# New rows' copies and one turned copy in eight to VectorE, the gather of new probabilities to GpSimd, in an attention kernel

## The chip, the cores and the metric

The kernel runs on one core of one Trainium2 chip. The metric is the device time of one execution in microseconds (us); the number given for a kernel is the median of its runs. The program is one launch made of three stages, one after the other: projection, attention, and output projection with three small adapter layers.

## What is computed

The reference is, cut to what matters here:

```python
# x: 64 sequences of 32 new tokens, 512 wide. 32 query heads, 8 key/value heads, D = 128
q, k, v = x @ Wq.T, x @ Wk.T, x @ Wv.T            # per head
q, k = rope(rmsnorm(q), pos), rope(rmsnorm(k), pos)   # pos = cached length + place in the sequence
k_all = concat([k_cache[block_table], k])         # 512 cached keys + 32 new ones
v_all = concat([v_cache[block_table], v])
scores = where(valid, q @ k_all.T * SCALE, -1e30) # 4 query heads share a key head
o = softmax(scores) @ v_all
x = x + o @ Wo.T
x = x + base1(x) + lora1(x); x = x + lora2(x); x = x + base3(x) + lora3(x)
```

All in float32. Matrix products that need the accuracy are made as three products of a high part and a low part (`hi*hi + lo*hi + hi*lo`), so each operand is first rounded by ScalarE (`...h`) and the rest is found by VectorE (`...l`).

## The kernel before

**Projection** (`project`). The 2048 token rows are 16 tiles of 128; x comes in 8 pieces of two tiles, the weights in chunks of 512 columns, each chunk with 4 parts of the inner dimension (`kt`). ScalarE rounds a whole x piece (L331) and each `kt` of the weights (L335), VectorE takes the rests (L395, L400), and TensorE makes 12 products per tile and chunk (L543). The first tile waits `kt` by `kt`, the second follows when the first is complete. The last chunk is the second half of the v projection: ScalarE copies each product to `vout` (L370) and SyncE stores it (L270). At its end ScalarE loads the table of Exp with a one-element Exp (L381), and SyncE waits until the last v rows have landed (L283). All engines meet at the end of a stage.

**Attention** (`attend`). A unit is one key head of one sequence: 64 sequences of 8 units. Two sequences (16 units, `PAIR`) are one pass of a loop, which each engine has on its own: the first pass is written out, 31 passes are a hardware loop, and what lags behind the last is written out again. For a unit u,

* ScalarE rounds keys and queries (L773, `split_high`), VectorE takes the rest (L821, `split_low`),
* TensorE makes the scores in PSUM banks 0 and 1 (L899 to L901). There is one such pair of banks, so the scores of u+1 wait for the masking of u,
* VectorE adds the mask, finds the row minimum and writes the result to `probs` (L832, `mask_scores`). Ahead of it stand five waits in one group,
* ScalarE takes Exp with the row sum (L781),
* TensorE turns the 512 cached columns by four transposes into bank 2 or 3 (L911), ScalarE copies them out to `probsT` (L788, `turned_out`), and TensorE multiplies with v (L932, `weigh`).

The 32 new columns are treated once for four units: VectorE gathers them in `probs_new` (L844) and inverts the four row sums (L847), both in `gather_new`; TensorE turns them in one transpose (L920); ScalarE copies the result out (L796, `new_turned_out`). After the eighth unit TensorE multiplies them with the new v (L945, `weigh_new`); VectorE then scales the output in two pieces (L855, `normalize`) and transposes it in two (L866, `turn_out`), and SyncE stores it (L686).

In each step n of its program TensorE takes scores of unit n, the turn of n-2, the turn of new columns of n-3, and `weigh` of n-3. VectorE takes, in this order, a piece of `normalize` or `turn_out` where one is due (steps 6, 7 and 1, 3 of each eight), the mask of n-3, `split_low` of n-1, and the gather for n-4 (steps 3 and 7). The back edge of VectorE's loop therefore lies between the mask of the thirteenth unit of a pass (number 12) and that of number 13.

GpSimd, for each sequence b (`gather`, L745), makes the mask (L742) once all units of b-2 are masked, then starts four indirect DMAs for the cached v rows (L736) once the last `weigh` of b-2 is over. v and mask have two buffers each. SyncE loads keys and queries of b+1 (L662 to L671), 16 pages of 128 KB each.

**Output** (`finish`) isn't touched.

## Time and profile before

| | us |
|---|---|
| median of 3 runs (2347.99 to 2350.35) | 2348.5 |
| the profiled execution | 2342.9 |
| its span, first to last instruction | 2341.0 |
| mean granted TensorE clock | 0.992 |
| TensorE busy | 2276.9 (97%) |
| TensorE weight load busy | 2016.9 (86%) |
| VectorE busy | 1587.8 (68%) |
| ScalarE busy | 1614.6 (69%) |
| GpSimd busy | 851.2 (36%) |

The span falls in three stages: projection to about 532 us, attention from there to about 1740 us, output to 2341 us. A busy TensorE in this table is not a TensorE at its peak: matmuls are pipelined and their ends are modelled, so the short waits of the attention stage show only in the distances between the starts of instructions.

### The profile page before, as it was taken

The numbers are of one execution on the slowest core, as the hardware profiler recorded it, in microseconds if no ns is written. First come the engines' busy times: TensorE is split into PE (matmuls) and PEld (weight loads), VectorE is DVE, ScalarE is ACT, GpSimd is POOL, SyncE is SP. The second block draws the span as 40 slices with busy tenths as digits, with TensorE's granted clock in tenths as the row PEclk, the third lists the DMA queues.
The fourth block names the chain that finished last, engine by engine and source line by source line (L and its number), as shares of the span: only waits on it lengthen the run. The fifth ranks groups of instructions, "written<-read, shape, count | busy, mean of one in ns | idle before, by whom it ended". The sixth has DMA issues, their size and how long they took to land. (4 is left out here: it accounts for less than half of the span.)

```text
span 2341.0 us, 52906 instructions
## 1 busy us (share of the span) xinstructions
PE 2276.9 (97%) x15264; PEld 2016.9 (86%) x15264; DVE 1587.8 (68%) x2845; ACT 1614.6 (69%) x4486; POOL 851.2 (36%) x819
## 2 busy tenths in 40 slices
PE   8999999998999999999999999999978999999998
PEld 7888888887998999999999999999975777777776
DVE  5799999955887888888888888888865222222222
ACT  4888888856887898888888988888865222222222
POOL 1233323313333343333333333343314444444443
PEclk9999999998999999999999999999989999999999
DMA  5344434448998888988889889898957333333332
GB/s 203 90 134 138 126 114 131 115 142 285 355 324 290 291 301 296 305 297 293 298 292 310 295 301 300 288 305 294 302 169 225 95 95 103 94 95 102 94 97 61
DMA packets 422142, 494.26 MB, mean 211 GB/s; under 512 B 39557, under 2 KB 342709, under 8 KB 419640
## 3 DMA queue, kind: packets, MB, share of 16 engines
q1 hardware_dynamic: 376312, 346.16, 45.7%
q0 software_dynamic: 45760, 147.31, 19.0%
q8 instruction: 25, 0.41, 0.1%
q14 instruction: 45, 0.37, 0.1%
HBM read 289.90 MB, written 88.08 MB: 161 GB/s over the span
## 5 line engine op out<-in xcount | busy, mean ns | idle before, releaser
L932 PE MATMUL banks<-a_v,a_probsT 128*128 128x128 f32 x4096 | 542.8, 276 | 0.0
L832 DVE CUSTOM_DVE_ANT_0 a_probs<-banks,a_mask 128x544 f32<-128x544 f32 x512 | 370.9, 724 | 190.1 <-PE banks L901 144.1
L932 PEld LDWEIGHTS banks<-a_v,a_probsT 128*128 128x128 f32 x4096 | 499.2, 192 | 0.2 <-DMA a_v<-in_v_rows,e_vrow 0.2
L781 ACT ACTIVATE a_probs<-a_probs,a_nmax 128x544 f32<-128x544 f32 x512 | 386.5, 755 | 24.6 <-DVE a_nmax L832 23.0
L736 POOL DMA_INDIRECT a_v<-in_v_rows,a_vrow_now x248 | 251.6, 1015 | 382.9 <-PE banks L932 324.3
L899 PE MATMUL banks<-a_kqhi 128*128 128x272 f32 x1024 | 338.6, 331 | 19.4 <-DVE a_nmax L832 7.6
L788 ACT COPY a_probsT<-banks 128x512 f32<-128x512 f32 x512 | 300.9, 588 | 80.4 <-PE banks L911 60.9
L911 PE MATMUL banks<-e_ident,a_probs 128*128 128x128 f32 x2048 | 308.5, 273 | 4.0 <-ACT a_probsT_new L796 4.0
L543 PE MATMUL banks<-p_wh,p_xh 128*128 128x512 f32 x768 | 299.8, 390 | 7.5 <-DVE p_wl L400 7.5
L1141 POOL DMA_INDIRECT f_down<-in_down,f_down_now x192 | 216.1, 1126 | 243.9 <-PE banks L1322 198.5
L543 PE MATMUL banks<-p_wh,p_xl 128*128 128x512 f32 x768 | 299.4, 390 | 0.0
L543 PE MATMUL banks<-p_wl,p_xh 128*128 128x512 f32 x768 | 299.2, 390 | 0.0
L901 PE MATMUL banks<-a_kqhi,a_kqlo 128*128 128x272 f32 x1024 | 297.7, 291 | 0.0
L900 PE MATMUL banks<-a_kqlo,a_kqhi 128*128 128x272 f32 x1024 | 296.7, 290 | 0.0
L742 POOL TENSOR_SCALAR a_mask<-e_key_pos,a_seqlen_now 128x544 f32<-128x544 f32 x62 | 156.2, 2519 | 350.6 <-DVE a_nmax L832 350.6
L308 POOL TENSOR_TENSOR p_rinv<-p_mean_sq,p_minus_half 128x8 f32<-128x8 f32 x80 | 134.7, 1684 | 351.9 <-DVE p_mean_sq L460 351.9
L1280 PE MATMUL banks<-f_woh,f_oh 128*128 128x512 f32 x512 | 227.1, 444 | 24.5 <-DVE f_wol L1248 22.7
L911 PEld LDWEIGHTS banks<-e_ident,a_probs 128*128 128x128 f32 x2048 | 244.2, 140 | 4.3 <-issue 4.2
L899 PEld LDWEIGHTS banks<-a_kqhi 128*128 128x128 f32 x1024 | 193.5, 189 | 45.5 <-issue 36.0
L1158 ACT CAST f_oh<-f_o_raw 128x512 fp32r<-128x512 f32 x128 | 79.7, 623 | 218.7 <-PE banks L1280 206.7
L350 ACT ACTIVATE p_xstage<-banks 128x128 f32<-128x128 f32 x640 | 174.9, 321 | 76.8 <-PE banks L543 75.4
L821 DVE TENSOR_TENSOR a_kqlo<-a_kqraw,a_kqhi 128x672 fp32r<-128x672 f32 x256 | 219.8, 859 | 8.5 <-ACT a_kqhi L773 8.5
(123 smaller groups left out, 4333.5 us busy)
## 6 DMA issues: line engine op xcount, KB each, us to landing
a_kqraw<-a_kcache SPq DMA_DIRECT2D x448, 128.0 KB
e_first_keys<-a_kcache SPq DMA_DIRECT2D x432, 128.0 KB
q_scratch<-p_xstage SPq DMA_DIRECT2D x128, 256.0 KB, 2.8
o_scratch<-a_oT SPq DMA_DIRECT2D x128, 256.0 KB, 5.1
f_o_raw<-o_scratch SPq DMA_DIRECT2D x128, 256.0 KB
e_first_keys<-q_scratch SPq DMA_DIRECT2D x32, 512.0 KB
a_kqraw<-q_scratch SPq DMA_DIRECT2D x32, 512.0 KB
p_wraw<-in_w_all SPq DMA_DIRECT2D x11, 1024.0 KB, 5.5
```

The lines of the kernel that those rows point to most:

```text
L543: last = pe.matmul(ps[:, n % BANKS, :], x_part[:, t // X_TILES, kt, cols], w_part[:, c, kt, :], start=(kt == 0 and x_part is xh and w_part ...
L736: pool.indirect_dma_start(v[:, par, j, :], None, a["v_rows"], bass.IndirectOffsetOnAxis(ap=rows[:, j:j + 1], axis=0)).then_inc(v_loaded[pa ...
L781: act.activation(probs[:, n % SLOTS, :], probs[:, n % SLOTS, :], ACT.Exp, bias=nmax[:, par:par + 1], scale=-1.0, accum_out=sums[:, n % SLO ...
L788: act.copy(probsT[:, par, :, :].rearrange("k j q -> k (j q)"), ps[:, turn_bank(n), :])\
L821: dve.tensor_tensor(kqlo[:, n % RING, :].rearrange("d (j s) -> d j s", s=PSIZE), kqraw[par][:, :, n % HK, :], kqhi[:, n % RING, :].bitcast ...
L832: dve.tensor_tensor_reduce(probs[:, n % SLOTS, :].rearrange("q (a k) -> q a k", a=2), ps[:, 0:2, 0:HALF_KEYS], mask[:, (n // HK) % 2, :].r ...
L899: pe.matmul(out, kqhi[:, slot, q_cols], kqhi[:, slot, keys], start=True, stop=False)
L900: pe.matmul(out, kqhi[:, slot, q_cols], kqlo[:, slot, keys], start=False, stop=False)
L901: last = pe.matmul(out, kqlo[:, slot, q_cols], kqhi[:, slot, keys], start=False, stop=True)
L911: last = pe.transpose(ps[:, turn_bank(n), P * j:P * j + P], probs[:, n % SLOTS, P * j:P * j + P], ident[:, :])
L932: last = pe.matmul(ps[:, OUT_BANK + n % HALF_HEADS, out_cols(half)], probsT[:, par, j, :], v[:, b_par, j, D * (n % HK):D * (n % HK) + D], ...
L1280: last = pe.matmul(ps[:, par, :], o_part[:, c % 2, h, :], w_part[:, QUARTER * c + h, :], start=(c == 0 and h == 0 and o_part is oh and w_p ...
```

## The change

* **Attention.** The gather of new probabilities goes to GpSimd (a new `gather_new(b, half)` there, in between the mask and the v fetches of the next sequence). VectorE keeps the reciprocals (`invert_sums`). The copy of the turned new columns (`new_turned_out`) goes from ScalarE to VectorE. The copy of the turned probabilities (`turned_out`) of unit 7 of each sequence goes from ScalarE to VectorE; the other seven stay.
* **Start of attention.** SyncE no longer waits for the stores of v at the end of the projection but ahead of the first load of new v; `vout` and `oT` share one buffer, so VectorE waits for these stores ahead of its first use of it. Exp's table is loaded 11 tiles earlier, between two copies of v. TensorE makes 8 products of the identity with itself that nobody reads ahead of the first scores, and 4, 4 and 3 after the first three.
* **Start of the projection.** x and weights of the first piece come, are rounded and are used `kt` by `kt`, for two tiles at a time. TensorE makes 16 products of zeros while it waits. GpSimd loads the constants only after the second x piece is rounded.

```diff
+def keep_warm(pe, out, tile, times):
+    for _ in range(times):
+        pe.matmul(out, tile, tile, start=True, stop=True)
 ...
-            def load_first_w():
+            def load_first():
                 for kt in range(KT):
+                    sp.dma_start(xstage[:, 0, kt, :], a["xT"][:, 0, kt, :]).then_inc(first_x_loaded[kt], 16)
                     sp.dma_start(wraw[:, 0, kt, :], a["w_all"][0][:, kt, :]).then_inc(first_w_loaded[kt], 16)
 ...
             over_pairs(sp, body)
-            for par in range(2):
-                sp.wait_ge(v_stored[par], 16 * V_UNITS // 2)
 
         @block.gpsimd
         def _(pool):
+            pool.wait_ge(x_hi_ready, KT + 1)
 ...
+                    if kind == LAST and n == TILES + TILES // 4:
+                        act.wait_ge(exponent_ready, 1)
+                        act.activation(warm[:, :], minus_half[:, 0:1], ACT.Exp)
 
             over_pairs(act, body)
-            act.wait_ge(exponent_ready, 1)
-            act.activation(warm[:, :], minus_half[:, 0:1], ACT.Exp)
 ...
+            pe.wait_ge(warm_ready, 1)
+            keep_warm(pe, ps[:, BANKS - 1, 0:P], by_sin[:, 0, :], 16)
+            for kt in range(KT):
+                pe.wait_ge(w_lo_ready, kt + 1)
+                for t in range(X_TILES):
+                    one_k(t, t, 0, kt)
 ...
+        BY_VECTOR = HK - 1
 ...
-        oT = sb("oT", [P, HALVES, HALF_HEADS * REP * SEQ])
+        oT = early.vout
 ...
+            def gather_new(b, half):
+                first = HALF_HEADS * half
+                wait_all(pool, pool_passed, (probs_ready, HK * b + HALF_HEADS * (half + 1)),
+                         (new_turned, HALVES * b + half - 1))
+                pool.tensor_copy(probs_new[:, half, :, :], probs[:, first:first + HALF_HEADS, CACHED:KEYS])\
+                    .then_inc(new_gathered, 1)
+
+            def prepare(i, par):
 ...
                 make_mask(par, seqlen_now[:, par:par + 1])
+                gather_new(pool.snap(b - 1), 0)
                 wait_all(pool, pool_passed, (mask_ready, b + 1), (pv_done, HK * (b - 1)))
                 fetch_values(par, vrow_now[:, par, :])
+                gather_new(pool.snap(b - 1), 1)
 ...
             def step(i, n):                                   # ScalarE
-                if (n - 6) % HALF_HEADS == HALF_HEADS - 1 and there(i, n - 6):
-                    new_turned_out(i, n - 6)
-                if there(i, n - 5):
+                if there(i, n - 5) and (n - 5) % HK != BY_VECTOR:
                     turned_out(i, n - 5)
 ...
             def step(i, n):                                   # VectorE
                 if there(i, n - 3):
                     mask_scores(i, n - 3)
+                if (n - 5) % HK == BY_VECTOR and there(i, n - 5):
+                    turned_out(i, n - 5)
+                if last_of_group(n - 6) and there(i, n - 6):
+                    new_turned_out(i, n - 6)
                 if there(i, n - 1):
                     split_low(i, n - 1)
                 if last_of_group(n - 4) and there(i, n - 4):
-                    gather_new(i, n - 4)
+                    invert_sums(i, n - 4)
 ...
             pe.wait_ge(early.ident_ready, 2)
+            keep_warm(pe, ps[:, turn_bank(1), 0:P], ident[:, :], 8)
 ...
+                if isinstance(i, int) and i == 0 and n < 3:
+                    keep_warm(pe, ps[:, turn_bank(1), 0:P], ident[:, :], 4 if n < 2 else 3)
```

## Rows read from the trace of the kernel before

**Rows 1.** Busy time by stretch: each engine's us (instructions), TensorE clock, DMA share, GB/s.

```profile
536.70:558.70 22.00, 16.50 (x101) 15.16 (x101) 10.64 (x23) 10.56 (x23) 9.79 (x11) 0.77 0.98 339
715.00:1730.00 1015.00, 1008.50 (x8894) 980.35 (x8893) 825.37 (x1758) 904.53 (x1867) 372.02 (x376) 1.00 0.88 293
```

**Rows 2.** Timeline, first 15 us: start, duration, engine, line, operation [idle before <-releaser].

```profile
7.48 0.77 PE L543 MATMUL banks<-p_wh,p_xh 128*128 128x512 f32 x1 [7.48 <-DVE p_wl L400]
11.36 1.05 ACT L331 CAST p_xh<-p_xstage 128x1024 fp32r<-128x1024 f32 x1 [1.24 <-DMA p_xstage<-in_xT]
12.44 1.23 DVE L395 TENSOR_TENSOR p_xl<-p_xstage,p_xh 128x1024 fp32r<-128x1024 f32 x1 [1.59 <-ACT p_xh L331]
14.77 0.39 PE L543 MATMUL banks<-p_wh,p_xh 128*128 128x512 f32 x1
```

**Rows 3.** Timeline where the projection ends and the attention begins.

```profile
526.94 5.77 SPq L270 DMA_DIRECT2D v_scratch<-p_vout  x3
...
531.77 0.59 ACT L370 COPY p_vout<-banks 128x512 f32<-128x512 f32 x1 [2.13 <-PE banks L543]
532.37 1.28 ACT L381 ACT_TABLE_LOAD   x1
533.66 0.20 ACT L381 ACTIVATE p_warm<-p_minus_half 128x1 f32<-128x1 f32 x1
534.86 0.30 SPq L708 DMA_DIRECT2D a_block_table<-in_block_table  x1
```

**Rows 4.** Timeline of ScalarE at the first keys of the second sequence.

```profile
558.65 0.75 ACT L773 CAST a_kqhi<-a_kqraw 128x672 fp32r<-128x672 f32 x1 [5.40 <-DMA a_kqraw<-in_k_cacheT]
```

**Rows 5.** Timeline of VectorE in one pass of the attention loop.

```profile
1246.54 0.21 DVE L844 COPY a_probs_new<-a_probs 128x128 f32<-128x128 f32 x1
1246.67 0.17 DVE L847 RECIPROCAL a_rsum<-a_sums 128x4 f32<-128x4 f32 x1
1247.52 0.72 DVE L832 CUSTOM_DVE_ANT_0 a_probs<-banks,a_mask 128x544 f32<-128x544 f32 x1 [0.68 <-PE banks L911]
...
1254.40 0.72 DVE L832 CUSTOM_DVE_ANT_0 a_probs<-banks,a_mask 128x544 f32<-128x544 f32 x1 [0.28 <-PE banks L911]
...
1261.75 0.72 DVE L832 CUSTOM_DVE_ANT_0 a_probs<-banks,a_mask 128x544 f32<-128x544 f32 x1 [0.27 <-PE banks L901]
...
1262.40 0.85 DVE L821 TENSOR_TENSOR a_kqlo<-e_first_keys,a_kqhi 128x672 fp32r<-128x672 f32 x1
1263.17 0.68 DVE L855 TENSOR_TENSOR a_o_out<-banks,a_rsum 128x512 f32<-128x512 f32 x1
1263.85 0.72 DVE L832 CUSTOM_DVE_ANT_0 a_probs<-banks,a_mask 128x544 f32<-128x544 f32 x1
```

**Rows 6.** Timeline of VectorE at unit 13 of the last pass, behind the loop.

```profile
1727.31 0.17 DVE L847 RECIPROCAL a_rsum<-a_sums 128x4 f32<-128x4 f32 x1
1727.85 0.72 DVE L832 CUSTOM_DVE_ANT_0 a_probs<-banks,a_mask 128x544 f32<-128x544 f32 x1 [0.37 <-PE banks L901]
```

**Rows 7.** Timeline: one sequence's v fetch; weight loads that need v; landing times, 1000 to 1700.

```profile
1260.71 1.01 POOL L736 DMA_INDIRECT a_v<-in_v_rows,a_vrow_now  x1 [5.23 <-PE banks L932]
...
1264.56 1.62 POOL L736 DMA_INDIRECT a_v<-in_v_rows,a_vrow_now  x1 [0.30 <-issue]
...
1262.52 0.75 ACT L781 ACTIVATE a_probs<-a_probs,a_nmax 128x544 f32<-128x544 f32 x1
...
1279.80 0.97 PEld L932 LDWEIGHTS banks<-a_v,a_probsT 128*128 128x128 f32 x8
...
DMA to landing us min/median/max: 4.8/6.8/8.3
```

**Rows 8.** A timeline row, two groups of instructions, one wait (us, times, longest), 745 to 1695.

```profile
534.97 0.50 DVE L815 TENSOR_SCALAR a_mask<-e_key_pos,e_seqlen 128x544 f32<-128x544 f32 x1 [31.85 <-PEq L110]
...
L742 POOL TENSOR_SCALAR a_mask<-e_key_pos,e_seqlen 128x544 f32<-128x544 f32 x1 | 2.1, 2112 | 0.1
L796 ACT COPY a_probsT_new<-banks 128x128 f32<-128x128 f32 x128 | 34.0, 266 | 28.3 <-PE banks L920 28.2
...
ACT a_probsT L788 <- PE banks L911: 46.1, 78, 0.8
```

More of the change, by code:

```diff
@@ L100, in __init__ @@
         self.ident = sb("ident", [P, P])
+        self.vout = sb("vout", [P, 2, CH])
+        self.v_stored = [ctx.enter_context(nc.semaphore(f"e_v_stored{par}")) for par in range(2)]
         self.kq_loaded = [ctx.enter_context(nc.semaphore(f"e_kq_loaded{par}")) for par in range(2)]
@@ L152, in project @@
         x_lo_ready = sem("x_lo_ready")
+        first_x_loaded = [sem(f"first_x_loaded{kt}") for kt in range(KT)]
         first_w_loaded = [sem(f"first_w_loaded{kt}") for kt in range(KT)]
@@ L162, in project @@
         v_copied = sem("v_copied")
[L163 removed]
+        v_stored = early.v_stored
+        warm_ready = sem("warm_ready")
         normalized = sem("normalized")
@@ L710, in _ @@
             load_keys(1, 1, 0, a["k_cacheT"])
+            for stored in early.v_stored:
+                sp.wait_ge(stored, 16 * TOKENS // P)
             load_new_v(0, 0)
@@ L760, in _ @@
             make_mask(1, seqlen[:, 1:2])
+            gather_new(0, 0)
             fetch_values(1, vrow[:, GATHERS:2 * GATHERS])
+            gather_new(0, 1)
             with pool.Fori(1, BATCH // 2) as i:
                 for par in range(2):
-                    gather(i, par)
+                    prepare(i, par)
+            for half in range(HALVES):
+                gather_new(BATCH - 1, half)
         @block.scalar
@@ L872, in step @@
             def step(i, n):
+                if isinstance(i, int) and i == 0 and n == HK:
+                    for stored in early.v_stored:
+                        dve.wait_ge(stored, 16 * TOKENS // P)
                 for lag, part in ((OUT_LAG, normalize), (TURN_LAG, turn_out)):
```

94 lines of the change are left out of this document (51 added, 43 removed).

## The prediction

> **What bounds the kernel now.** I read busy time by stretch first. In the attention loop TensorE is at full clock and shows next to no idle time, while VectorE is busy for 825 of 1015 us and ScalarE for 905 [rows 1]. That looks like TensorE's bound, and ScalarE next. The distances between starts say more. The masks of units 3 and 4 start at 1261.75 and 1263.85, 2.10 us apart, and here VectorE has no gap: mask 0.65 (to the next start), rest of the keys 0.77, scaling 0.68 [rows 5]. In the same 2.10 us TensorE's own work for a unit just fits. So a unit costs 2.10 at best, and VectorE may carry up to 0.68 beside mask and rest before it is late. The reader is to look for masks that come later than 2.10 after the one before, for these hold back the next scores (one pair of banks). One such place is the mask of unit 13: it starts 0.85 after the reciprocal before it [rows 5], but only 0.54 after it in the last pass, behind the loop, where TensorE is what it waits for [rows 6]. The back edge of VectorE's loop lies there, so this is time of VectorE's own on the path, 31 times. Another is the mask of unit 0, 0.28 late behind a transpose [rows 5].
>
> ScalarE is not on this path: it waits itself for TensorE's turns, 78 times for 46.1 us in 950 us of the loop [rows 8]. Taking copies from it shortens no chain that ends in the scores.
>
> Outside the loop there are three waits: the start (scores of nothing until 7.48), the seam between projection and attention (last copy of v ends 532.36, attention starts 534.86), and the second sequence's keys, for which ScalarE waits 5.40 us until 558.65 [rows 2 to 4].
>
> **The change part by part.**
>
> *Start of the projection.* TensorE starts at 7.48, at half clock for most of the first tile, and the third tile starts at 14.77. That tile needs the second x piece, which is complete at 12.44 + 1.23 = 13.67 [rows 2]: 1.1 us of spare. With `kt` by `kt` loading and two tiles per `kt` the first two tiles end earlier, and the x piece becomes the limit: gain 14.77 - 13.67 = 1.1. The products of zeros and the late constants lie beside waits. Ends: the piece lands later because four more loads stand before it in SyncE's queue (gain 0.3), or earlier because the constants no longer share the DMA engines (gain 2.0). I take **-1.1**.
>
> *Seam.* Three things end before 534.86: the table load and its Exp at 533.86, the last v store (issued last of three that end at 532.71) with its landing, and ScalarE's copy at 532.36 [rows 3]. After the change only the copy and the issue of the store are left, so the stage can end at about 532.7 plus what the meeting of the engines costs. If that meeting costs 1.0 (533.86 to 534.86, if ScalarE was last) the gain is 1.2; if the landing was last and the meeting costs little it is 2.0. I take the second, less 0.1: **-1.9**, since the store's landing must fall somewhere between 532.7 and 534.86. The moved table load stands in a gap of 2.13 us ahead of each v copy [rows 3], which hides its 1.28 + 0.20.
>
> *First sequence.* At the mean clock of 0.77 [rows 1] the first units are slow; the idle products may mend that. I cost it at nothing: in unit 8 everything waits for keys at 558.65, with DMA at 0.98 of its capacity in that stretch, and a faster first sequence only makes the wait of 5.40 longer [rows 1, 4]. These keys start with the stage, so they keep the 1.9. GpSimd's second v fetch now waits for the first gather, which leaves the keys more of the DMA: 0 to 1 us, not counted.
>
> *Loop, taken off VectorE:* the gather, 0.13 from its start to that of the reciprocal [rows 5], four times a pass. Where VectorE has spare time it is worth nothing. At unit 13 it stands ahead of the back edge, on the path: 31 x 0.13 = **-4.0**. Ends: 0, if the back edge is worked through beside the copy and not after it, and 31 x 0.31 = -9.6, if the whole difference between 0.85 and 0.54 goes.
>
> *Loop, put on VectorE:* the copy of unit 7 stands between the masks of units 1 and 2. It reads 128x512 from PSUM with one operand. The nearest rows: 0.50 for 544 elements with one operand from SBUF [rows 8], 0.68 for 512 from PSUM with two [rows 5]. With either end the chain is 0.65 + 0.50 + 0.77 = 1.92 to 0.65 + 0.68 + 0.77 = 2.10, which still fits. The two copies of new columns are a quarter as long (0.27 on ScalarE [rows 8]) and fit with ease: 0.65 + 0.27 + 0.77 = 1.69. The rest of the keys behind them is two units ahead of its use. TensorE multiplies with unit 7's copy only after the scores of unit 2 and two turns, when VectorE has long been at the mask of unit 2. So **0**; bound on the other side in rival C. The Trainium skill (VectorE: DVE Perf Modes, "The TRN2 errata") gives VectorE `120 + elements` cycles of 0.96 GHz for a copy out of PSUM, an estimate of 0.66 us, which lies within the range and changes nothing.
>
> *Loop, put on GpSimd:* two copies of 128x128 per sequence. Nearest rows: 2.11 for 128x544 [rows 8], a quarter of it 0.50; I take 0.5, with ends 0.2 and 0.7. The first one waits for Exp of unit 3 (ends about 1263.4) and stands ahead of the v fetch, which began at 1260.71 and now begins at about 1263.4 + 0.2 + 0.5 + 0.6 = 1264.7, 4.0 later. The fourth DMA moves from 1264.56 to 1268.6 and lands 6.8 (at most 8.3) later, at 1275.4 to 1276.9; TensorE needs it from 1279.80 [rows 7]. Hidden, with 2.9 us to spare. The fetch now lies over the next keys' loads instead of ahead of them, so landings grow; the keys had been just in time. TensorE wants the gathered rows 3 us later than they are ready.
>
> *End of attention:* the same chain by other engines, 0.
>
> Sum: -1.1 - 1.9 - 4.0 = **-7.0**. Profiled execution: 2342.9 - 7.0 = 2335.9. The runs' median lies 5.6 above it, so 2348.5 - 7.0 = **2341.5**.
>
> **Rivals.**
>
> *A. Only the ends gain.* The back edge doesn't start earlier, or VectorE's added waits eat the 0.13. For it: the gap ahead of mask 13 is put down to something other than VectorE in the row, so I know its place but not its parts. -3.0: 2345.5. Also the form in which the change doesn't do what it says: ScalarE, which it relieves, was not the limit.
>
> *B. v comes too late (slower).* The fetch's shift of 4.0 eats the slack if landing takes over 8.3 + 2.9 = 11.2 us for the last DMA. Against it: 8.3 was the longest. For it: DMA at 0.88 of its capacity [rows 1] and a full overlap with the keys. Half a microsecond too late in 62 sequences is +31 - 7 = +24: 2372.5.
>
> *C. VectorE becomes the bound (slower).* After a transpose the mask of unit 0 starts 0.28 late though TensorE was ready [rows 5]. If the copy of unit 7 brings such a gap, the interval is 0.65 + 0.68 + 0.77 + 0.24 = 2.34, and 62 x 0.24 = +15 comes on top: +8, 2356.5. It decides from 0.68 for copy and gap together on.
>
> *D. GpSimd's copy holds VectorE up (slower).* If VectorE's rest of the keys can't run while GpSimd's copy does, each sequence pays up to 0.5 where the two meet on the path: 62 x 0.5 = +31, 2372.5. By the times above the copies fall at about 1263.7 and 1272.2, beside scaling, transpose and mask, and not beside the rest of the keys (1262.40 to 1263.17 in that sequence) [rows 5].
> The Trainium skill (SBUF — State Buffer, "Who interferes with whom") says that a VectorE instruction with two SBUF inputs and a GpSimd one that reads SBUF exclude each other for a whole instruction, and whoever comes second waits. By that rule D can happen wherever the times shift.
>
> **How the numbers follow.** Forecast 0.50; A 0.22; C 0.14; B 0.08; D 0.06. The forecast's own range is 2336 to 2346 (loop part 0 to -9.6, start 0.3 to 2). The range over all reaches from 2336 to 2352, takes in A and half of C and leaves out B, D and the rest of C, about 0.2. A measurement can tell some 0.2%, 4.7 us. Faster by more: the forecast but for its weakest tenth, with a bit of A: 0.48. Within: the rest of these two and the small cases of B to D: 0.28. Slower by more: 0.24.
>
> **What would show it.** Third tile at about 13.7; stage start at about 533; the mask of unit 13 at 0.72 or less after the reciprocal's former place, a pass of the loop shorter by 0.13; VectorE's 128x512 copy at 0.5 to 0.68 and 2.10 between masks 1 and 2 of a sequence (C: more); no idle time before L932's weight loads that ends with a DMA (B: some); rows of the rest of the keys at 0.85 as before (D: longer). Wrong would be above all a change in the distance between masks at places that no edit touches: 0.05 us in each of 496 units is 25 us.

## The result, and the profile after

| | before | after |
|---|---|---|
| median of 11 runs, us | 2346.56 (2343.71 to 2356.86) | 2334.74 (2322.35 to 2340.1) |
| ratio, 95% interval | | 0.9941 [0.9927, 0.9956] |
| profiled execution, us | 2342.9 | 2338.92 |
| its span, us | 2341.0 | 2337.1 |
| mean granted TensorE clock | 0.992 | 0.993 |

The changed kernel is 0.6% faster, some 13.8 us (0.0059 x 2346.56; the medians differ by 11.8) where 7.0 were forecast, and its time lies below the stated range of 2336 to 2352. The runs of the changed kernel spread over 18 us, which is more than the whole gain, and its profiled execution is one of the slower ones. The experiments show where the gain comes from, and a part of the spread. Most of the gain doesn't come from where I put it.

The page of the kernel after, busy time of each engine: the work has moved as meant, ScalarE has 47.4 us less (1614.6 to 1567.2), VectorE 53.6 more.

```profile
PE 2280.3 (98%) x15334; PEld 2021.8 (87%) x15334; DVE 1641.4 (70%) x2913; ACT 1567.2 (67%) x4297; POOL 921.0 (39%) x947
```

Busy time by stretch of the kernel after, the two stretches of [rows 1]; columns are the stretch, its us, then PE, PEld, DVE, ACT, POOL (instructions), TensorE clock, DMA share, GB/s.

```profile
536.70:558.70 22.00, 17.41 (x117) 16.34 (x115) 9.89 (x22) 10.19 (x21) 8.82 (x9) 0.84 1.02 351
715.00:1730.00 1015.00, 1011.10 (x8930) 984.22 (x8931) 873.94 (x1819) 869.22 (x1711) 433.52 (x489) 1.00 0.88 293
```

In the loop TensorE runs 8930 instructions in the same 1015 us, 36 more than before. The DMA is as full as before in the loop (0.88), and no emptier in the first stretch (1.02 against 0.98).

**Start of the projection.** Timeline of the kernel after: start, duration, engine, line, operation [idle before <-releaser].

```profile
6.68 0.50 PE L544 MATMUL banks<-p_wh,p_xh 128*128 128x512 f32 x1 [0.37 <-DVE p_wl L410]
...
11.23 0.62 ACT L342 CAST p_wh<-p_wraw 128x512 fp32r<-128x512 f32 x1 [2.48 <-DMA p_wraw<-in_w_all]
12.55 1.05 ACT L345 CAST p_xh<-p_xstage 128x1024 fp32r<-128x1024 f32 x1 [0.71 <-DMA p_xstage<-in_xT]
...
14.91 0.50 PE L544 MATMUL banks<-p_wh,p_xh 128*128 128x512 f32 x1 [0.62 <-DVE p_xl L414]
```

TensorE starts 0.8 earlier than at [rows 2], but then the last part of the weights arrives late (ScalarE waits 2.48 for it), the second x piece is rounded at 12.55 and not at 11.36, and the third tile starts at 14.91, 0.14 later than before.

**Seam.** Timeline of the kernel after where the attention begins.

```profile
532.05 0.58 ACT L380 COPY e_vout<-banks 128x512 f32<-128x512 f32 x1 [2.13 <-PE banks L544]
533.39 0.30 SPq L732 DMA_DIRECT2D a_block_table<-in_block_table  x1
...
533.44 2.02 PE L88 MATMUL banks<-e_ident 128*128 128x128 f32 x16 [1.43 <-PEq L118]
```

From the last copy of v to the start of the stage it is 1.34, and was 3.09 at [rows 3]: 1.75 less.

**Loop.** Timeline of VectorE of the kernel after in one pass: masks of units 12 and 13, then 15, 0, 1 and 2.

```profile
1243.75 0.72 DVE L865 CUSTOM_DVE_ANT_0 a_probs<-banks,a_mask 128x544 f32<-128x544 f32 x1
...
1245.20 0.17 DVE L875 RECIPROCAL a_rsum<-a_sums 128x4 f32<-128x4 f32 x1
1246.18 0.72 DVE L865 CUSTOM_DVE_ANT_0 a_probs<-banks,a_mask 128x544 f32<-128x544 f32 x1 [0.82 <-PE banks L964]
...
1250.65 0.72 DVE L865 CUSTOM_DVE_ANT_0 a_probs<-banks,a_mask 128x544 f32<-128x544 f32 x1 [0.49 <-PE banks L954]
...
1252.99 0.72 DVE L865 CUSTOM_DVE_ANT_0 a_probs<-banks,a_mask 128x544 f32<-128x544 f32 x1 [0.22 <-PE banks L964]
...
1253.64 1.13 DVE L854 TENSOR_TENSOR a_kqlo<-e_first_keys,a_kqhi 128x672 fp32r<-128x672 f32 x1
...
1255.18 0.72 DVE L865 CUSTOM_DVE_ANT_0 a_probs<-banks,a_mask 128x544 f32<-128x544 f32 x1 [0.32 <-PE banks L954]
1255.83 0.69 DVE L884 COPY a_probsT<-banks 128x512 f32<-128x512 f32 x1
1256.43 0.85 DVE L854 TENSOR_TENSOR a_kqlo<-e_first_keys,a_kqhi 128x672 fp32r<-128x672 f32 x1
1257.37 0.72 DVE L865 CUSTOM_DVE_ANT_0 a_probs<-banks,a_mask 128x544 f32<-128x544 f32 x1
```

From mask 12 to mask 13 it is 2.43, as it was before (2.43 from 1245.09 to 1247.52, the mask of [rows 5]). The gather is gone, but the mask now comes 0.98 after the reciprocal where it came 0.85 after it. Mask 0 comes 2.34 after mask 15 (before: 2.40), a place that no step of mine touched. The copy of unit 7 (L884) takes 0.69, and 0.60 to the next start, and masks 1 and 2 are 2.19 apart, as before.

GpSimd's new copy and the v fetch behind it: timeline of GpSimd of the kernel after, and the landing times of L762 from 1000 to 1700.

```profile
1243.51 0.29 POOL L776 COPY a_probs_new<-a_probs 128x128 f32<-128x128 f32 x1 [5.64 <-ACT a_probs L821]
1244.38 1.01 POOL L762 DMA_INDIRECT a_v<-in_v_rows,a_vrow_now  x1 [0.58 <-issue]
...
DMA to landing us min/median/max: 4.6/7.4/9.3
```

The copy takes 0.29, and v lands in at most 9.3 us instead of 8.3 [rows 7]. TensorE doesn't wait for v in the loop.

**What ScalarE waits for** in the loop, 745 to 1695, kernel before and then kernel after (us in total, times, longest).

```profile
ACT a_probsT L788 <- PE banks L911: 46.1, 78, 0.8
ACT a_probsT_new L796 <- PE banks L920: 22.2, 98, 0.3
ACT a_probs L781 <- DVE a_nmax L832: 15.8, 76, 0.2
ACT a_kqhi L773 <- DMA a_kqraw<-a_kcache: 1.3, 2, 1.1
```

```profile
ACT a_probsT L830 <- PE banks L964: 61.0, 104, 1.0
ACT a_probs L821 <- DVE a_nmax L865: 46.8, 129, 0.6
```

The last row of before has no counterpart after: ScalarE no longer waits for keys in the loop at all. With 1.3 us it looks like nothing, and I had read past it. It is what the experiments turned on.

### The profile page after: what moved, and what is told of

Its sections match the earlier page's. It is cut to its first block and busy times, and to the rows that moved or that the text cites. A ratio compares the mean times of both kernels' runs of the same rounds, so it can differ in the third digit from the quotient of the medians.

```text
span 2337.1 us, 53149 instructions
## 1 busy us (share of the span) xinstructions
PE 2280.3 (98%) x15334; PEld 2021.8 (87%) x15334; DVE 1641.4 (70%) x2913; ACT 1567.2 (67%) x4297; POOL 921.0 (39%) x947
## 5 line engine op out<-in xcount | busy, mean ns | idle before, releaser
L830 ACT COPY a_probsT<-banks 128x512 f32<-128x512 f32 x448 | 262.2, 585 | 112.7 <-PE banks L964 84.1
L762 POOL DMA_INDIRECT a_v<-in_v_rows,a_vrow_now x248 | 293.9, 1185 | 98.1 <-issue 98.1
L776 POOL COPY a_probs_new<-a_probs 128x128 f32<-128x128 f32 x128 | 37.2, 290 | 556.9 <-ACT a_probs L821 556.9
L854 DVE TENSOR_TENSOR a_kqlo<-e_first_keys,a_kqhi 128x672 fp32r<-128x672 f32 x256 | 226.6, 885 | 0.3 <-ACT a_kqhi L813 0.2
```

What stands on the lines that cost most here:

```text
L762: pool.indirect_dma_start(v[:, par, j, :], None, a["v_rows"], bass.IndirectOffsetOnAxis(ap=rows[:, j:j + 1], axis=0)).then_inc(v_loaded[pa ...
L830: act.copy(probsT[:, par, :, :].rearrange("k j q -> k (j q)"), ps[:, turn_bank(n), :])\
L854: dve.tensor_tensor(kqlo[:, n % RING, :].rearrange("d (j s) -> d j s", s=PSIZE), kqraw[par][:, :, n % HK, :], kqhi[:, n % RING, :].bitcast ...
```

## The experiments

Eleven new kernels ran, and the changed kernel once more (after_again). "Ratio" is to the kernel before, with its 95% interval. It is not the quotient of the two medians, and with four runs the two can differ by a few us: for v_later the ratio says 13 us, the medians say 9.8. "Keys, loop" is what ScalarE waits for keys from 745 to 1695, "keys, second sequence" the same from 530 to 570, and "keys, unit 70" the longest wait between 570 and 745; all three from the view of waits of the one profiled execution. "Stage to unit 8" is the time from SyncE's first issue in the attention (534.86 at [rows 3]) to the first score of unit 8. "96 to 480" is the time from the first score of unit 96 to that of unit 480, both read from the starts of TensorE's scores. The changed kernel, in the profile shown above, has 28.15 and 881.80.

| kernel | median, us | ratio | stage to unit 8 | keys, second sequence | keys, unit 70 | keys, loop | 96 to 480 |
|---|---|---|---|---|---|---|---|
| before | 2347.8 to 2349.4 | 1 | 26.57 | 5.4 | 6.7 | 1.3 | 886.93 |
| start_only | 2348.86 | 1.0002 [0.9992, 1.0011] | 29.07 | 6.6 | 6.4 | 8.3 | 891.33 |
| seam_only | 2345.67 | 0.9992 [0.9983, 1.0001] | 27.18 | 3.6 | 6.9 | 8.4 | 891.50 |
| attention_only | 2331.45 | 0.9937 [0.9915, 0.9959] | 23.05 | 0.3 | 6.1 | none | 881.65 |
| after_again | 2338.02 | 0.9942 [0.9921, 0.9963] | 28.80 | 3.7 | 9.0 | none | 881.85 |
| gather_only | 2331.11 | 0.9929 [0.9912, 0.9945] | 22.29 | 0.3 | none | none | 885.96 |
| copies_only | 2348.33 | 0.9999 [0.9989, 1.0009] | 27.48 | 6.3 | 6.6 | 20.1 | 892.73 |
| v_later | 2338.92 | 0.9945 [0.9924, 0.9966] | 22.93 | none | 9.1 | none | 886.37 |
| no_idle_products | 2328.84 | 0.9908 [0.9891, 0.9924] | 22.69 | none | 10.6 | none | 881.69 |
| attention_edge | 2329.38 | 0.9924 [0.9907, 0.9941] | 22.66 | 0.2 | none | none | 881.90 |
| new_copies_only | 2351.85 | 1.0011 [1.0001, 1.0021] | 26.14 | 5.1 | 6.4 | 19.8 | 892.23 |
| late_switch | 2321.16 | 0.9889 [0.9872, 0.9905] | 21.98 | none | 0.8 | none | 882.03 |
| late_switch_edge | 2322.18 | 0.9891 [0.9874, 0.9907] | 21.98 | none | 0.6 | none | 882.05 |

Each kernel has one profile, so the wait at unit 70 is not to be read as a property of a kernel in this table except where the text says so.

### Which part makes the gain

Three kernels each make one part of the change: start_only the loads, rounding and products of the first piece; seam_only what lies between projection and attention with the idle products; attention_only the work that moves between ScalarE, VectorE and GpSimd. The fourth is the changed kernel once more, beside them.

> Only the start of the projection is changed (first piece of x and weights by kt, products of zeros, late constants); seam and attention stay as before. My prediction's term: -1.1 us, third tile at 13.7 instead of 14.77. Rival, from the one profile of the changed kernel (third tile at 14.91): the loads are spread over more queue entries, the last weight part lands at about 11.2, and the term is 0 in some executions and up to -2 in others, so the third tile lies anywhere from 12.7 to 15.

> Only the seam is changed (waits for the v stores moved, Exp's table earlier, vout and oT shared, idle products around the first scores). My prediction: -1.9 us, kept to the end. Rival: the stage starts 1.5 us earlier but the second sequence's keys don't land earlier, because the loads are bound by the DMA engines, so the eighth unit starts at the same time and the total is 0. A second rival: the clock is warm in the first sequence and through the key waits, and that is worth more than 2 us in the median.

> Only the attention loop is changed (gather by GpSimd, new rows' copies and every eighth turned copy by VectorE). My prediction: -4.0 us, all of it at the mask of unit 13. Rival, from the profile of the changed kernel: nothing at unit 13, but 0.05 at unit 0, 0.07 at unit 8 and 0.05 at unit 12 of each pass, 31 x 0.17 = -5 us. Second rival for the rest of the measured -12: the later fetch of v lets the key loads of the first eight sequences land earlier, and the stall at the ninth sequence (7 us before) shrinks; then this kernel alone shows -8 or more.

> The changed kernel itself once more, for a second trace. If its parts are additive, its time is before plus the three others' differences. If the runs' spread (2322 to 2340) comes from the waits for keys at sequences 2 and 9 and from the first loads, the starts of units 0 to 16 and 64 to 80 differ from the first trace by several us while the 24 passes from unit 96 to 480 take 881.8 us as in the first.

Measured: 1.0002, 0.9992, 0.9937 and 0.9942. The attention part alone makes the whole gain of the change. What start and seam bring is at the edge of what the runs can tell (0.9992 is 1.9 us, with an interval from -4.0 to +0.2), so for these two I read all fourteen profiles (before, the changed kernel and the twelve of this table). The last copy of v starts between 531.77 and 533.45 in the eight with the former start (median 532.7) and between 530.61 and 532.28 in the six with the new one (median 531.9): 0.8 earlier, with a scatter larger than that, and the profile of before is the earliest of its eight. From that copy to the start of the stage it is 3.09 to 3.11 in all eight with the former seam, and 1.34 or 1.35 in all six with the new one.

Waits of ScalarE for keys in the loop, in the profile of start_only, whose attention is that of before, line for line:

```profile
ACT a_kqhi L795 <- DMA a_kqraw<-a_kcache: 8.3, 6, 2.2
```

The same attention waits 8.3 us here, 8.4 in seam_only, and 1.3 in the profile of before, and from unit 96 to 480 it takes 891.33, 891.50 and 886.93. So the profiled execution of before was one with little of this wait. Its time was 5.6 below the median of the runs; the prediction noted that and carried it over as a constant.

### Which step of the attention part

gather_only moves the gather to GpSimd and nothing else; copies_only moves the two kinds of copies from ScalarE to VectorE and leaves the gather on VectorE.

```diff
 # gather_only, GpSimd; VectorE keeps the reciprocals only
+                gather_new(pool.snap(b - 1), 0)
                 wait_all(pool, pool_passed, (mask_ready, b + 1), (pv_done, HK * (b - 1)))
                 fetch_values(par, vrow_now[:, par, :])
+                gather_new(pool.snap(b - 1), 1)
 # copies_only, VectorE; the same two go from ScalarE
+                if (n - 5) % HK == BY_VECTOR and there(i, n - 5):
+                    turned_out(i, n - 5)
+                if last_of_group(n - 6) and there(i, n - 6):
+                    new_turned_out(i, n - 6)
```

> Of the attention change only the gather by GpSimd (with the later v fetch that comes with it); the copies stay on ScalarE. Theory: what VectorE loses here gives the 0.05 each at units 8 and 12 (a pass of 36.75 to 36.85 instead of 36.93), and the later fetch takes away the waits for keys: no ScalarE wait for keys in the loop (1.3 to 8.4 us in the three traces without the later fetch), unit 8 starts about 22 us after the stage start instead of 26.6. Together -10 to -15 us. Rival: the relief of ScalarE does it, then this kernel is at -3 at most.

> Of the attention change only the copies to VectorE; the gather stays on VectorE, v is fetched as before. Theory: the keys are as late as before (several us of ScalarE waits in the loop, unit 8 as before), passes of 36.9; total 0, and slower by some us if VectorE with gather and copies is over 2.10 at one place. Rival: ScalarE's relief (0.59 + 2 x 0.27 per sequence) was what counted, then this kernel alone shows -8 or more.

Measured: 0.9929 for the gather, 0.9999 for the copies. But the gather leaves every distance between units in a pass as it was: the pass is 36.9 in both, and at unit 13 the median distance is 2.44 in both. It shortens nothing on VectorE. What it does is in GpSimd's queue: the v fetch stands behind the gather there and starts later.

The copies do the opposite. They shorten the pass (below) by about 0.18, and the time from 96 to 480 still grows. Waits of ScalarE in the loop of copies_only:

```profile
ACT a_kqhi L774 <- DMA a_kqraw<-a_kcache: 20.1, 15, 3.0
```

### The v fetch by itself

v_later moves no work. It is the kernel before with one more condition ahead of GpSimd's v fetch, the one that the gather had brought along: Exp of the fourth unit of the sequence before.

```diff
-                wait_all(pool, pool_passed, (mask_ready, b + 1), (pv_done, HK * (b - 1)))
+                wait_all(pool, pool_passed, (mask_ready, b + 1), (pv_done, HK * (b - 1)),
+                         (probs_ready, HK * (b - 1) + HALF_HEADS))
 ...
+            wait_all(pool, pool_passed, (probs_ready, HALF_HEADS))
```

> The kernel before with one thing changed: GpSimd waits for Exp of the fourth unit of the sequence before it starts the v fetch, as it does implicitly in the change. No work is moved. Theory: the order of the DMA transfers alone makes the larger part of the gain, -6 to -12 us, with passes as before when no keys are late (36.93) but no wait for keys, and unit 8 some 4 us earlier. Rival: a later fetch alone can only cost or be neutral, 0 to +5, and the gain needs the moved work.

Measured: 0.9945 [0.9924, 0.9966], in the ratio as much as the whole change (8 to 18 us; 9.8 between the medians). The wait put in is large and costs nothing, and the waits for keys in the loop are gone. gather_only, with the same later fetch, has a median 7.8 us lower still. The two intervals overlap, and the largest difference between the two profiles is the wait at unit 70, 9.1 here and none there, so these runs can't tell whether the gather brings anything but the later fetch. Waits in the loop of v_later, GpSimd's and then all of ScalarE's:

```profile
POOL a_v L736 <- ACT a_probs L783: 448.3, 52, 8.7
...
ACT a_probsT L790 <- PE banks L913: 45.6, 77, 0.8
ACT a_probsT_new L798 <- PE banks L922: 22.6, 102, 0.3
ACT a_probs L783 <- DVE a_nmax L834: 16.0, 77, 0.2
```

How it works can be seen best at the second sequence. Timeline of the kernel before: SyncE's issue of the 16 key pages, GpSimd's second v fetch, and the first rounding of these keys is the row of [rows 4].

```profile
538.40 12.10 SPq L671 DMA_DIRECT2D a_kqraw<-in_k_cacheT  x16
...
543.46 1.02 POOL L736 DMA_INDIRECT a_v<-in_v_rows,e_vrow  x1 [0.27 <-issue]
```

The same of v_later, with the rounding:

```profile
539.48 9.54 SPq L671 DMA_DIRECT2D a_kqraw<-in_k_cacheT  x16
...
550.95 1.02 POOL L736 DMA_INDIRECT a_v<-in_v_rows,e_vrow  x1 [6.69 <-ACT a_probs L783]
...
555.27 0.75 ACT L775 CAST a_kqhi<-a_kqraw 128x672 fp32r<-128x672 f32 x1
```

Before, GpSimd issues v of the second sequence at 543.46, in the midst of the key pages, though v is wanted three units later than the keys. SyncE takes 12.10 us to issue its 16 loads. With v held back to 550.95 it takes 9.54, and the keys are there when ScalarE comes for them, 3.4 us earlier than at [rows 4] and after a start that was 1.1 later. The other profiles bear it out: where the second v fetch is issued 8.6 to 8.9 us after the start of the stage (the five kernels with the former fetch), the 16 issues take 10.8 to 13.9 us; where it comes 13.7 to 15.1 after it (the seven with the later fetch and no idle products), they take 9.1 to 10.4.

In the loop the same two streams share the DMA, at 0.88 of its capacity, once per sequence. Timelines of SyncE and GpSimd in one sequence, the last four of the 16 key loads and the first of the next v fetch; kernel before, where that first one is at 1260.71 [rows 7], and then v_later:

```profile
1260.26 2.44 SPq L671 DMA_DIRECT2D a_kqraw<-a_kcache  x4
```

```profile
1258.89 2.44 SPq L671 DMA_DIRECT2D a_kqraw<-a_kcache  x4
...
1262.85 1.01 POOL L736 DMA_INDIRECT a_v<-in_v_rows,a_vrow_now  x1 [8.70 <-ACT a_probs L783]
```

Before, the v fetch begins while the last keys are still being issued; in v_later it begins 1.5 us behind the last of them. The median over the loop is 1.0 to 1.1 ahead of the end of the key issue in all five profiles with the former fetch, which are the five that have waits for keys in the loop, and 1.0 to 1.6 behind it in all nine with the later one, which have none. That the keys come just in time before, so that their waits differ from run to run, is my reading of this: the landings of the keys themselves are not in the trace.

### The idle products

no_idle_products is the changed kernel without TensorE's products of the identity in the attention stage (those of zeros at the start of the projection stay).

```diff
-            keep_warm(pe, ps[:, turn_bank(1), 0:P], ident[:, :], 8)
 ...
-                if isinstance(i, int) and i == 0 and n < 3:
-                    keep_warm(pe, ps[:, turn_bank(1), 0:P], ident[:, :], 4 if n < 2 else 3)
```

> The changed kernel without the idle products at the start of attention. Theory: the idle products make the first scores faster, so that GpSimd's second v fetch starts earlier and takes DMA time from the second sequence's keys; without them unit 8 starts 1.5 us (the earlier seam) plus 0 to 3 us earlier than in the changed kernel (561.5), at 557 to 560, and the total is 2 to 4 us below the changed kernel's. Rival: the idle products' warm clock pays; without them it is 0 to 3 us slower.

Measured: 0.9908 [0.9891, 0.9924], median 2328.84 against 2334.74 and 2338.02 for the kernel with them. They are not neutral, they cost 6 to 9 us by the medians. The interval of the result, from 0.9927 on, lies just above this one, that of after_again, from 0.9921 on, overlaps with it. Timeline of the kernel after, TensorE's products with v in the first sequence, and ScalarE's first rounding of the next keys:

```profile
544.89 0.49 PE L985 MATMUL banks<-a_v,a_probsT 128*128 128x128 f32 x2 [1.41 <-DMA a_v<-in_v_rows,e_vrow]
548.12 0.79 PE L985 MATMUL banks<-a_v,a_probsT 128*128 128x128 f32 x2 [2.74 <-DMA a_v<-in_v_rows,e_vrow]
...
559.11 0.75 ACT L813 CAST a_kqhi<-a_kqraw 128x672 fp32r<-128x672 f32 x1 [3.22 <-DMA a_kqraw<-in_k_cacheT]
```

The same places without them:

```profile
547.01 0.49 PE L984 MATMUL banks<-a_v,a_probsT 128*128 128x128 f32 x2 [0.62 <-DMA a_v<-in_v_rows,e_vrow]
...
554.27 0.74 ACT L813 CAST a_kqhi<-a_kqraw 128x672 fp32r<-128x672 f32 x1
```

Busy time by stretch (columns as above), first with and then without them, 3 us right behind that wait for v:

```profile
548.50:551.50 3.00, 3.00 (x15) 3.00 (x15) 1.00 (x3) 0.33 (x1) 1.61 (x2) 0.50 1.04 376
```

```profile
548.50:551.50 3.00, 3.00 (x28) 3.00 (x27) 2.43 (x7) 2.68 (x6) 2.17 (x3) 1.00 1.08 326
```

With them the first scores do run at full clock: the granted clock is 1.00 (the 2.4 GHz level) from 537 to 545, where it is 0.50 (1.2 GHz) without, and the scores are 2.1 us apart instead of 2.8. But that only brings TensorE sooner to a v that isn't there. It sits idle for 1.41 and 2.74 us of the wait for it, and then has the clock at 0.50, just when it has 1.00 without the idle products: units 4 and 5 take 3.92 and 2.67 us instead of 2.11 and 2.16. So of the 5.5 us between the profiles 3.4 are lost ahead of the keys: unit 7 starts 23.96 us into the stage, and after 20.59 without (23.52 in after_again, whose clock is 0.50 in this stretch too).

The rest is the keys. Exp of the fourth unit comes sooner, which lets GpSimd's second v fetch go at 545.63 instead of 547.74, beside the keys. ScalarE waits 3.22 for them, and unit 8 comes 4.19 after unit 7 (5.28 in after_again) instead of 2.11. From the start of the stage to unit 8 it is 28.15 and 28.80 with the idle products, 22.69 without: what the later v fetch had brought in this sequence (21.98 to 23.05 in the kernels that have it and no idle products, 26.14 to 29.07 in those that have neither) is lost again. In seam_only, where v is fetched early and the idle products are in, it is 27.18, which lies within the 26.14 to 29.07 of the early fetch without them.

### The back edge of VectorE's loop

The prediction's largest term stood on the back edge. attention_edge is attention_only with VectorE's loop cut at another place, so that the edge lies ahead of the mask of unit 3.

```diff
-            over_units(dve, step, TURN_LAG[1])
+            SHIFT = 6
+            for n in range(PAIR + SHIFT):
+                step(0, n)
+            with dve.Fori(1, BATCH // 2 - 1) as i:
+                for n in range(SHIFT, PAIR + SHIFT):
+                    step(i, n)
+            for n in range(SHIFT, PAIR + TURN_LAG[1]):
+                step(BATCH // 2 - 1, n)
```

> The attention-only version, with VectorE's loop cut at another place: its back edge lies between the masks of units 2 and 3, where a unit takes 3.02 us, instead of between those of units 12 and 13. The instructions and their order are the same. Theory: the back edge delays the mask of unit 13 by 0.34 and those of 14, 15 and 0 to 2 by some 0.1 each, about 0.8 us a pass; moved, unit 13 follows 12 in 2.10 to 2.15, and 29 passes give 15 to 25 us against attention_only. Rival: unit 13's delay belongs to the place in the sequence pair or to another engine's loop; then it stays at 2.43 and the time is the same.

Measured: 0.9924 [0.9907, 0.9941] beside 0.9937 [0.9915, 0.9959]: no difference, where I had expected 15 to 25 us. Timeline of VectorE of attention_edge, masks 2 and 3, and then 12 and 13:

```profile
1242.89 0.72 DVE L840 CUSTOM_DVE_ANT_0 a_probs<-banks,a_mask 128x544 f32<-128x544 f32 x1
...
1246.28 0.72 DVE L840 CUSTOM_DVE_ANT_0 a_probs<-banks,a_mask 128x544 f32<-128x544 f32 x1 [0.56 <-PE banks L942]
...
1266.75 0.72 DVE L840 CUSTOM_DVE_ANT_0 a_probs<-banks,a_mask 128x544 f32<-128x544 f32 x1
...
1268.85 0.72 DVE L840 CUSTOM_DVE_ANT_0 a_probs<-banks,a_mask 128x544 f32<-128x544 f32 x1 [0.50 <-PE banks L932]
```

Mask 13 now comes 2.10 after mask 12 instead of 2.43, and mask 3 comes 3.39 after mask 2, where the median of this distance in attention_only is 2.96. I had taken the long interval there for slack, and it has none. Nor is that distance all of it: by the medians over 24 passes the units behind the edge are late as well. Away from its old place the masks of 13, 14 and 0 to 2 come closer by 0.34, 0.16, 0.07, 0.09 and 0.09; at the new place those of 3 to 6 move apart by 0.42, 0.18, 0.10 and 0.08, and three more shift by up to 0.10 both ways. All told it is 0.74 less at the one place and 0.74 more at the other, and the pass is as long as before (36.74 and 36.73). So the edge costs some 0.7 us of each pass, an estimate from these distances, over twice what the one interval ahead of mask 13 shows, and it costs that at either place: 96 to 480 is 881.90 against 881.65.

### Which of the copies shortens the pass

new_copies_only moves the copies of the turned new columns alone to VectorE.

```diff
 # ScalarE
-                if (n - 6) % HALF_HEADS == HALF_HEADS - 1 and there(i, n - 6):
-                    new_turned_out(i, n - 6)
 # VectorE
+                if last_of_group(n - 6) and there(i, n - 6):
+                    new_turned_out(i, n - 6)
```

> The kernel before with only the two copies of new rows moved from ScalarE to VectorE; the copy of unit 7 stays on ScalarE, the gather on VectorE. Asks which of the two moved copies takes the 0.05 each from units 0, 8 and 12. If the new rows' copies do it, these units show 2.35, 2.29 and 2.10 as in copies_only; if the turned copy does, 2.40, 2.35 and 2.16 as before. Keys are as late as before, so the total is within 5 us of before.

Measured: 1.0011 [1.0001, 1.0021], some 2.6 us slower than before, with waits for keys of 19.8 us in the loop. The median distances from the scores of a unit to those of the next, by its place in the pass; its mask comes as far behind the mask ahead of it (places not named agree within 0.02):

| | unit 0 | unit 8 | unit 12 | unit 13 | pass |
|---|---|---|---|---|---|
| before, gather_only, v_later | 2.40 | 2.34 | 2.16 | 2.44 | 36.93 |
| after, attention_only, copies_only, new_copies_only | 2.35 | 2.29 | 2.10 | 2.43 | 36.75 |

The 0.18 per pass come with the new columns' copies. They took 0.27 each [rows 8] on ScalarE, and three masks of sixteen come 0.05 to 0.06 sooner without them there. Over 24 passes that is 4.4 us, and that is what lies between kernels without waits for keys: 96 to 480 is 885.96 and 886.37 with these copies on ScalarE, 881.65 to 882.05 with them on VectorE. In the whole time of single kernels this is within the scatter: attention_only, with the copies moved, has the median of gather_only, without (2331.45 and 2331.11). Where v still cuts into the keys the shorter pass gives it all back: the keys come no sooner, and waits grow from 8.3 to 20.1.

### The wait at unit 70

The largest part of what is left of the spread is one wait. The first eight sequences read their keys from HBM and store them to a cache in SBUF, a part each; from the ninth on the keys come from there. Before that SyncE waits for the last part. Waits of SyncE from 670 to 720, kernel before:

```profile
SPq L717 <- DMA a_kcache<-in_k_cacheT: 8.1, 1, 8.1
```

Behind it stand the loads of the next keys, and ScalarE waits 6.7 us for these, in after 9.3, in no_idle_products 10.6, in gather_only not at all. SyncE's wait goes with it: it is 5.0 and 5.7 in the two profiles where ScalarE doesn't wait (attention_edge and gather_only), and 6.8 to 8.3 in the ten where ScalarE waits 6.1 to 10.6. late_switch is no_idle_products with sequences 8 and 9 still reading their keys as the first eight did, so that this wait comes two sequences later.

```diff
+            for b in (CACHE_PARTS, CACHE_PARTS + 1):
+                sequence(b, b % 2, a["k_cacheT"])
 ...
-            with sp.Fori(CACHE_PARTS // 2, BATCH // 2 - 1) as i:
+            with sp.Fori(CACHE_PARTS // 2 + 1, BATCH // 2 - 1) as i:
```

> The changed kernel without idle products in attention, and with two more sequences' keys loaded from DRAM before the switch to the copy of the cache in SBUF. Theory: the stall at units 70 to 73 (0 to 11.5 us in nine traces, 6.7 us would be the time of these three units without it) comes from SyncE's wait for the last part of the cache; it goes, the spread of the runs shrinks to a few us, and the median is 6 to 10 us below no_idle_products. Rival: the DMA engines are full there, the wait moves to the next switch or to v, and the time is the same.

> late_switch with VectorE's back edge moved as in attention_edge: the sum of both, about 2348 - 20 (no idle products) - 8 - 20 = 2300 us. Rival: with shorter passes the keys or v come too late again, and less than 5 us of the edge's gain is left.

Measured: 0.9889 [0.9872, 0.9905], median 2321.16, runs from 2320.41 to 2325.34, and 0.9891 [0.9874, 0.9907] with VectorE's edge moved as well, where I had expected about 2300 us; the moved edge brings nothing here either. The longest wait of ScalarE from 570 to 745 in late_switch:

```profile
ACT a_kqhi L815 <- DMA a_kqraw<-in_k_cacheT: 0.8, 1, 0.8
```

The long wait is gone in both profiles, and the spread is smaller: 5 us between the four runs, against 10 between the four of no_idle_products and 18 between the eleven of the changed kernel. Against no_idle_products the median is 7.7 us lower, but the two intervals overlap, and two of the kernels without this edit showed no long wait either, so the runs make the gain likely and don't prove its size. From unit 70 to 73 it takes 6.59 us, as three units should, against 16.89 in the profile of the changed kernel (703.99 to 720.88). late_switch beats both kernels, by 26 us the one before and by 12 to 17 us the changed one.

## Why the prediction was wrong, step by step

**"the keys had been just in time"; the shift of the v fetch costed at nothing.** This is the step that failed. I had seen that the fetch starts 4.0 us later and asked only whether v would still be in time; it was (landing up to 9.3, no wait for v in the loop), as forecast. I had also written, for the first sequence, that this "leaves the keys more of the DMA: 0 to 1 us, not counted", and for the loop, that the landings of v would grow. The other side of the same sharing, that the keys' own landings shrink, I had priced for one sequence, at 1 us at most and then at nothing, and not for the other 62. v_later measures the term alone: 0.9945, some 13 us with an interval from 8 to 18 (9.8 between the medians), as much as the whole change. Of it 3.6 us lie in the second sequence, by the two profiles (26.57 to 22.93 from the start of the stage to unit 8; the other kernels with an early fetch and no idle products took from 0.4 less to 2.5 more than the 26.57), the rest in waits of the loop.

**The base.** That second part couldn't be sized from the profile of before, where these waits are 1.3 us. The warning was the 5.6 us between the profiled execution and the median. Four other executions with an early v fetch have 8.3 to 20.1 us of it. The prediction took the 5.6 as a constant, while they are the very term that the change removes: the profiled executions of before and after differ by only 4.0, the medians by 12.

**Start of the projection, -1.1.** About 0.8 over fourteen executions, within the ends of 0.3 and 2.0, but its interval in start_only (1.0002 [0.9992, 1.0011]) holds nothing as well. The size came for the wrong reason, as the third tile doesn't start at 13.7: four more loads ahead of it make the second x piece later (rounded at 11.31 to 12.39 before, at 12.19 to 12.79 in five of six after), as the lower end had it.

**Seam, -1.9: right, 1.75.** "These keys start with the stage, so they keep the 1.9" held too. What failed is the step beside it, the idle products, "I cost it at nothing": they cost 6 to 9 us, 5.5 to 6.1 of them between the stage's start and unit 8. I had asked whether a faster first sequence gains, and it loses: about 3 us by a longer wait for v and the half clock that follows it, and 2 to 3 because GpSimd fetches the next v sooner, beside these very keys.

**Unit 13, 31 x 0.13 = -4.0: nothing.** Rival A had this outcome: the back edge is on the path, but though it starts 0.13 earlier, the mask behind it doesn't. Why the 0.13 is lost no run shows. Mask 12 to mask 13 stays at 2.43. The edge's cost ahead of mask 13, read from [rows 5] against [rows 6] as up to 0.31, was about right: attention_edge takes 0.34 away there. Its cost to the pass was not, as the units behind it lose about as much again: some 0.7 in all, so that 31 x 0.31 was no bound on what a loop without the edge might gain.

**"Taking copies from it shortens no chain."** Wrong by 0.18 per pass, -5.5 us over 31 passes. ScalarE's many waits for TensorE's turns showed that it is idle often, not that it is idle where three units wait. Which wait passes the 0.27 on to them is still open: in the rows the mask of unit 0 waits for TensorE before and after.

**Put on VectorE, 0, and rival C.** Right: the copy of unit 7 takes 0.69, 0.60 to the next start, within the bounds of 0.50 and 0.68, and masks 1 and 2 stay 2.19 apart (I had given 2.10 for this place, whose distance before I hadn't read).

**Put on GpSimd, 0, and rivals B and D.** The copy took 0.29, in the bounds of 0.2 to 0.7. B didn't occur. What D describes is seen beside GpSimd's mask, not beside its copy, and off the path, below.

**The sum.** Forecast: start -1.1, seam -1.9, gather at unit 13 -4.0, together -7.0. Measured: start -0.8, seam -1.75, order of v and keys -13, new copies -5.5, idle products +6 to +9, together -12 to -15, where the ratio of the change says -13.8. With the medians' 9.8 for the order it is -9 to -12, where the medians of the change say -11.8. Without the idle products the terms make -21 by the ratio (no_idle_products: -21.6, 0.0092 x 2348.7) and -18 by the medians (-19.9). The larger terms are known to some 5 us each, so that they agree this well is in part luck.

Still open, and not tried: what makes SyncE's wait for the last part of the cache vary between 5.0 and 8.3 us; a loop without a back edge (two passes in one); and v held back still further.

## What to carry to other kernels

When an edit moves an issue of DMA, price both sides of it: whether that transfer is still in time, and which transfers it no longer stands beside. With the DMA near its capacity, the order in which two engines issue what is wanted at different times can be worth more than all the arithmetic that is moved; hold back what is wanted later. A wait that is small in one profile and whose kernel's runs scatter, or whose profiled time lies below their median, should be looked for in a second profile before it is called small, and a faster stretch (here idle products that hold the clock up) gains only if what it triggers sooner doesn't cut into what it needs next, and if it doesn't run into a wait that takes the clock away again.

## What was unexpected of the hardware

* Holding back GpSimd's four indirect loads by 7.5 us (543.46 to 550.95) makes SyncE's issue of 16 loads of 128 KB shorter, 12.10 to 9.54 us. In the loop the later fetch stands beside the first of the next keys' loads instead of the last of the present ones, and there it is the first 12 issues that take longer: 8.2 to 8.5 us (medians of nine profiles) against 7.8 in the five with the former fetch. So the time that SyncE needs to issue its loads depends on what else is in the DMA.
* Idle products held the granted clock at 1.00 until TensorE came to a wait for data (1.41 and 2.74 us idle); right behind it the clock was 0.50. They moved the slow stretch from units 0 to 2 to units 4 and 5.
* A back edge of VectorE's loop makes the next mask 0.34 us late at one place and 0.42 at another, the units behind it lose about as much again (0.74 per pass at both places), and beginning it 0.13 sooner doesn't bring the mask behind it sooner.
* VectorE beside GpSimd: groups of instructions of VectorE in the kernel after, 1000 to 1700 (busy us, mean ns | idle before), and then two rows of GpSimd's timeline: the mask of the kernel after and that of the kernel before.

```profile
L854 DVE TENSOR_TENSOR a_kqlo<-e_first_keys,a_kqhi 128x672 fp32r<-128x672 f32 x154 | 136.4, 886 | 0.0
L854 DVE TENSOR_TENSOR a_kqlo<-a_kqraw,a_kqhi 128x672 fp32r<-128x672 f32 x152 | 129.8, 854 | 0.0
```

```profile
1253.35 2.10 POOL L768 TENSOR_SCALAR a_mask<-e_key_pos,a_seqlen_now 128x544 f32<-128x544 f32 x1 [0.28 <-POOL a_seqlen_now L786]
```

```profile
1252.94 2.54 POOL L742 TENSOR_SCALAR a_mask<-e_key_pos,a_seqlen_now 128x544 f32<-128x544 f32 x1 [5.95 <-DVE a_nmax L832]
```

The rest of the keys is 1.13 instead of 0.85 at 1253.64, where it begins while GpSimd's mask runs from 1253.35 to 1255.45, and the mean of the form that meets it is 886 ns against 854. 26 of the 52 masks in the loop meet it like this. The Trainium skill (SBUF — State Buffer, "Who interferes with whom") has the two exclude each other and the second wait for a whole instruction. By that VectorE would have been held until 1255.45, 1.8 us. The row shows 0.28, so the measurement decides: there is an interference, but a small one. The other way round the trace comes nearer to the rule. In the kernel before the rest of the keys starts first, at 1252.65, and GpSimd's mask from 1252.94 takes 2.54 instead of 2.10, though GpSimd's spans are rough in a profile.
